# A fused attention and expert kernel: VectorE turns seven more hidden tiles, sums of values replace a matrix of ones, and the first loads are asked for in another order

## The edit

The prologue asks for tiles 0 to 3 of x alone, and for the context after the fourth has landed; TensorE turns those four tiles first, and values follow the queries. VectorE sums the later half of each batch's context positions (`sum_positions`), one product by `wh` makes sums of values (`C`), and one product in `mix` of every even tile adds them in place of four products with ones. VectorE turns the hidden tile in steps 5 to 49 instead of 9 to 46. GpSimd makes the low parts of pieces 9 to 16 of version 1, and ScalarE the high parts in steps 2, 3, 4, 5 and 8.

```diff
@@ -81,7 +81,11 @@
 
 EARLY = 8
 PIECE_AT = {2: (8,), 5: (9,), 8: (10,), 11: (11,), 14: (12,), 16: (13,), 17: (14,), 18: (15,), 19: (16,)}
-TURNS = {s: range(3 * (s - 2), min(3 * (s - 1), NP)) for s in range(2, 8)}
+
+BY_VECTOR = 9
+TURNS = {2: range(0, 3), 3: range(3, 6), 4: range(6, 9), 5: range(9, 14), 8: range(14, NP)}
+
+TURNED_FROM, TURNED_TO = 5, FIRST + ROUTED + 1
 
 
 AT_PLACES = 4 * TILES * D
@@ -190,6 +196,11 @@
     gamma = sb("gamma", [P, D], AT_B + 61952)
     beta = sb("beta", [P, D], AT_B + 64000)
 
+
+    ctx_sums = sb("ctx_sums", [P, HEADS, B], AT_B + 68096)
+    sums = sb("sums", [P, D], AT_B + 66048, F32R)
+    select = sb("select", [P, B], AT_SEL, F32R)
+
     ZT = [sb("ZT_hi", [P, 2, KD, P], AT_Z, F32R), sb("ZT_lo", [P, 2, KD, P], AT_Z + 4096, F32R)]
     QT = sb("QT", [P, HEADS, CHUNK], AT_Z)
     Y = sb("Y", [P, D], AT_Y)
@@ -215,11 +226,11 @@
         return places[:, ROWS + 1:PLACES, :] if c % 2 == 0 else places[:, 0:ROWS, :]
 
     S_bank, ring = banks[0:4], banks[4:8]
-    O_bank, zT_bank, wo_bank, xn_bank, logit_bank = banks[3:5], banks[0:2], (banks[2], banks[6]), banks[5], banks[7]
+    O_bank, zT_bank, wo_bank, xn_bank, logit_bank = (banks[3], banks[5]), banks[0:2], (banks[2], banks[6]), banks[4], banks[7]
 
     x_land = [sem(f"x_land{q}") for q in range(XL)]
     x_again = [sem(f"x_again{q}") for q in range(ROWS)]
-    ctx_in, first_half = [sem(f"ctx_in{q}") for q in range(2)], sem("first_half")
+    ctx_in = [sem(f"ctx_in{q}") for q in range(2)]
     whT_in, wh_in, mask_in, wg_in, wo_in = sem("whT_in"), sem("wh_in"), sem("mask_in"), sem("wg_in"), sem("wo_in")
     gb_in, wr_in, gate_in, ident_in = sem("gb_in"), sem("wr_in"), sem("gate_in"), sem("ident_in")
     pad_zero, ones_set = sem("pad_zero"), sem("ones_set")
@@ -233,20 +244,22 @@
     xn2_ready, xn2_turned, xn2T_ready = sem("xn2_ready"), sem("xn2_turned"), keep["xn2T_ready"]
     xn2_out, pads_set = keep["xn2_out"], keep["pads_set"]
     first_in, first_done = sem("first_in"), sem("first_done")
+    ctx_summed, sums_hi, sums_ready, sums_zero, select_ready = (sem("ctx_summed"), sem("sums_hi"), sem("sums_ready"),
+                                                               sem("sums_zero"), sem("select_ready"))
     logits_done = keep["logits_done"]
 
 
-    plan = [("T", 0), ("V", 0), ("T", 1), ("T", 2), ("T", 3), ("V", 1)]
+    plan = [("T", i) for i in range(4)]
     for c in range(CHUNKS):
         plan += [("Q", c, h) for h in range(HEADS)]
-        plan += [("V", 2), ("V", 3)] if c == 0 else []
+        plan += [("V", i) for i in range(4)] if c == 0 else [("C",)] if c + 1 == CHUNKS else []
         for j in range(4):
             plan += [("T", 4 * c + 4 + j)] if c + 1 < CHUNKS else []
             plan += [("W", 4 * c + j)]
             plan += [("V", 4 * c + 4 + j)] if c + 1 < CHUNKS else []
     fill = {item: r for r, item in enumerate(plan)}
     by_act = {item: n + 1 for n, item in enumerate(x for x in plan if x[0] in "QW")}
-    by_dve = {item: n + 1 for n, item in enumerate(x for x in plan if x[0] in "TV")}
+    by_dve = {item: n + 1 for n, item in enumerate(x for x in plan if x[0] in "TVC")}
 
 
     turns = list(range(TILES))
@@ -277,6 +290,7 @@
         def load_ctx(c):
             if c >= 2:
                 sp.wait_ge(s_done, HEADS * (c - 1))
+                sp.wait_ge(ctx_summed, c - 1)
             sp.dma_start(ctxT(c), io["ctxT"].rearrange("(h p) n -> p h n", p=P)[:, :, c * CHUNK:(c + 1) * CHUNK]
                          ).then_inc(ctx_in[c % 2], 16)
 
@@ -299,12 +313,12 @@
         for i in range(4):
             load_x(i)
 
-        for half, done in ((0, first_half), (1, ctx_in[0])):
-            sp.dma_start(ctxT(0)[:, :, half * S:(half + 1) * S],
-                         io["ctxT"].rearrange("(h p) n -> p h n", p=P)[:, :, half * S:(half + 1) * S]).then_inc(done, 16)
-        sp.dma_start(wg_raw, io["wg"].rearrange("(k p) n -> p k n", p=P)).then_inc(wg_in, 16)
+        sp.wait_ge(x_land[3], 16)
+        load_ctx(0)
+        sp.dma_start(wh[:, :, :], io["wh"]).then_inc(wh_in, 16)
         for i in range(4, XL):
             load_x(i)
+        sp.dma_start(wg_raw, io["wg"].rearrange("(k p) n -> p k n", p=P)).then_inc(wg_in, 16)
         load_ctx(1)
         sp.dma_start(wo_raw, io["wo"].rearrange("(k p) n -> p k n", p=P)).then_inc(wo_in, 16)
         sp.dma_start(mask[:, :, :], io["mask"]).then_inc(mask_in, 16)
@@ -326,6 +340,7 @@
         load_ctx(3)
 
         sp.wait_ge(s_done, HEADS * 3)
+        sp.wait_ge(ctx_summed, CHUNKS)
         for piece in range(EARLY):
             load_first(piece)
         for i in range(ROWS):
@@ -344,6 +359,10 @@
         nc.gpsimd.memset(zeros[:, :], 0.0).then_inc(pad_zero, 1)
         nc.gpsimd.memset(ones[:, :], 1.0).then_inc(ones_set, 1)
         nc.gpsimd.memset(neg_half[:, :], -0.5).then_inc(ones_set, 1)
+        nc.gpsimd.memset(sums[:, :].bitcast(F32), 0.0).then_inc(sums_zero, 1)
+        pool.wait_ge(ident_in, 16)
+        nc.gpsimd.tensor_tensor(select[0:SUMS, :], ident[0:SUMS, 0:B], ident[0:SUMS, SUMS // 2:SUMS // 2 + B],
+                                ALU.add).then_inc(select_ready, 1)
         pool.wait_ge(ones_set, 2)
         for n, slot in enumerate(turns):
             if slot < TILES:
@@ -365,7 +384,6 @@
     def scalar(act):
         act.dma_start(ident[:, :], io["ident"]).then_inc(ident_in, 16)
         act.dma_start(whT[:, :, :], io["whT"]).then_inc(whT_in, 16)
-        act.dma_start(wh[:, :, :], io["wh"]).then_inc(wh_in, 16)
 
         def normalise(i):
             act.wait_ge(bias_ready, i + 1)
@@ -391,10 +409,10 @@
             for k in range(KD):
                 nc.scalar.activation(high[:, k, :], whole[:, k, :], ACT.Copy).then_inc(w_hi, 1)
 
+        normalise(0)
         act.wait_ge(ww_done, HEADS)
         nc.scalar.activation(wwT[0][:, :, :], S_bank[0][:, :].rearrange("p (h d) -> p h d", h=HEADS),
                              ACT.Copy).then_inc(ww_hi, 1)
-        normalise(0)
         normalise(1)
         turned_high(0)
         normalise(2)
@@ -425,6 +443,9 @@
         act.wait_ge(fill_done, fill[("W", 11)] + 1)
         for piece in range(EARLY):
             high_piece(nc, keep, act, piece)
+        act.wait_ge(fill_done, fill[("C",)] + 1)
+        act.wait_ge(sums_zero, 1)
+        nc.scalar.activation(sums[0:B, :], bank_of(("C",))[0:B, :], ACT.Copy).then_inc(sums_hi, 1)
         for j in range(4):
             take_gate(12 + j)
 
@@ -475,10 +496,7 @@
 
         def values(i):
             c = i // 4
-            if i < 2:
-                pe.wait_ge(first_half, 16)
-            else:
-                pe.wait_ge(ctx_in[c % 2], 16 * (c // 2 + 1))
+            pe.wait_ge(ctx_in[c % 2], 16 * (c // 2 + 1))
             for h in range(HEADS):
                 last = nc.tensor.matmul(bank_of(("V", i))[:, h * HD:(h + 1) * HD], ctxT(c)[:, h, columns(i)], wh[:, h, :],
                                         start=True, stop=True)
@@ -513,12 +531,16 @@
                 pe.wait_ge(*taken(plan[fill[item] - 4]))
 
         def mix(i):
+
+            if i % 2 == 0:
+                nc.tensor.matmul(O_bank[0][:, :], select[0:SUMS, i // 2:i // 2 + 1].to_broadcast([SUMS, P]),
+                                 sums[0:SUMS, :], start=True, stop=False, skip_group_check=True)
             for h in range(HEADS):
-                for tc in range(2):
-                    s0 = (i % 2) * P
-                    weights = AT[:, h, s0:s0 + P] if tc == 0 else AT[:, h, S:S + P] if i % 2 else ones[:, :]
+                for tc in range(1 + i % 2):
+                    weights = AT[:, h, tc * P + (i % 2) * P:tc * P + (i % 2) * P + P]
                     last = nc.tensor.matmul(O_bank[i % 2][:, h * HD:(h + 1) * HD], weights,
-                                            V[:, 2 * (i // 2) + tc, h * HD:(h + 1) * HD], start=(tc == 0), stop=(tc == 1))
+                                            V[:, 2 * (i // 2) + tc, h * HD:(h + 1) * HD], start=(i % 2 == 1 and tc == 0),
+                                            stop=(tc == i % 2), skip_group_check=True)
             last.then_inc(o_done, 1)
 
         def keep_busy(times):
@@ -534,27 +556,29 @@
                              stop=True).then_inc(ww_done, 1)
         keep_busy(7)
         pe.wait_ge(ident_in, 16)
-        turn_xn(0)
-        pe.wait_ge(wh_in, 16)
-        values(0)
-        for i in range(1, 4):
-            bank_free(("T", i))
+        for i in range(4):
             turn_xn(i)
-        bank_free(("V", 1))
-        values(1)
         pe.wait_ge(ww_ready, 1)
         for c in range(CHUNKS):
             for h in range(HEADS):
                 bank_free(("Q", c, h))
                 query(c, h)
             if c == 0:
-                for i in range(2, 4):
+                pe.wait_ge(wh_in, 16)
+                for i in range(4):
                     bank_free(("V", i))
                     values(i)
             for h in range(HEADS):
                 scores(c, h)
             if c == 0:
```

(51 more changed lines are left out.)

## What the kernel has to compute

```python
expo = idx[None, :] - idx[:, None]
D = jnp.where(expo[None, :, :] <= 0, gam[:, None, None] ** expo[None, :, :], 0.0)
...
scores = jnp.einsum('bshe,bthe->bhst', Q, K) / jnp.sqrt(jnp.float32(hd))
masked = scores * Dn[None, :, :, :]
A = jnp.maximum(jnp.abs(masked.sum(axis=0)), 1.0)
O = jnp.einsum('hst,bthe->bshe', A, V).reshape(b, s, dim)
...
Y = (O - mu) / jnp.sqrt(var + GN_EPS) * gn_gamma + gn_beta
W = jax.nn.relu(x @ wg_w)
return W * Y @ wo_w
...
# feed forward: one shared expert and the best 2 of 8
u = jnp.einsum('bsd,ehd->bseh', x, ew1)
v = jnp.einsum('bsd,ehd->bseh', x, ew3)
h = jax.nn.silu(u) * v
eo = jnp.einsum('bseh,edh->bsed', h, ew2)
return shared + jnp.einsum('bsed,bse->bsd', eo, gates)
```

## The kernel as it stood

| what | value |
|---|---|
| time, median of 3 (lowest to highest) | 844.68 us (844.37 to 845.49) |
| the profiled execution: its own time, its span | 846.31 us, 844.5 us |
| PE busy (TensorE matmuls), share of the span | 833.9 us, 99% |
| DVE (VectorE) busy | 623.9 us, 74% |
| POOL (GpSimd) busy | 374.2 us, 44% |
| ACT (ScalarE) busy | 260.5 us, 31% |
| PE's share of the chain of work that ended last | 91% |
| DVE transposes of the hidden tile (L1142) | 608, 389 ns each |
| POOL low parts of weights (L885), mean of one | 1276 ns |

### One profiled run, no edit

The page is one execution under the profiler, slowest core; times in us unless marked ns, Lnnn a source line. Parts: engine busy times, 40 slices in busy tenths (PEclk is TensorE's granted clock), DMA queues, the critical chain, the costliest instruction groups (busy, mean ns, idle before and its releaser), DMA issues.

```text
span 844.5 us, 14627 instructions
## 1 busy us (share of the span) xinstructions
PE 833.9 (99%) x4268; PEld 733.5 (87%) x4268; DVE 623.9 (74%) x1380; ACT 260.5 (31%) x585; POOL 374.2 (44%) x463
## 2 busy tenths in 40 slices
PE   7999999999999999999999999999999999999998
PEld 6888889898888888888888888888888888888887
DVE  4543588886585546888888888988888888862785
ACT  4354423334523332222222222222222222222221
POOL 1211013222016629496871949496392680003470
PEclk9999999999999999999999999999999999999999
DMA  9991313332419945355451636454262431114493
GB/s 338 384 363 63 107 56 108 111 102 69 152 45 331 296 175 159 112 159 150 134 161 53 190 106 180 125 161 147 60 200 86 120 119 45 50 51 134 123 292 124
DMA packets 89335, 125.53 MB, mean 149 GB/s; under 512 B 10432, under 2 KB 41280, under 8 KB 89280
## 3 DMA queue, kind: packets, MB, share of 16 engines
q1 hardware_dynamic: 43840, 78.52, 30.2%
q10 hardware_dynamic: 40320, 29.44, 10.9%
q0 software_dynamic: 5120, 16.78, 5.9%
HBM read 87.48 MB, written 37.22 MB: 148 GB/s over the span
## 4 chain that ended last, share of the span: by engine, by line
PE 91%; POOL 3%; DVE 3%; DMA 1%; ACT 1%; issue 1%; SPq 0%; DVEq 0%; ACTq 0%
PE bank L160 46%; PE bank L1050 21%; PE bank L601 5%; PE bank L497 4%; PE pair L520 4%; POOL w L885 2%; PE bank L1053 1%; PE bank L506 1%; PE pair L497 1%; PE bank L623 1%; PE bank L483 1%; PE pair L1038 1%; PE bank L490 1%; DMA places<-in_ctxT 1%; POOL w L875 1%; PE bank L610 1%
## 5 line engine op out<-in xcount | busy, mean ns | idle before, releaser
L160 PE MATMUL bank<-w,xT_hi 128*128 (+2 forms) x1320 | 299.5, 369 | 0.0
L160 PEld LDWEIGHTS bank<-w,xT_hi 128*128 128x128 f32 x1320 | 248.9, 189 | 23.7
L1142 DVE STREAM_TRANSPOSE pair<-hid 32x192 f32<-32x192 f32 x608 | 236.4, 389 | 7.7
L885 POOL TENSOR_TENSOR w<-places,w 128x512 fp32r<-128x512 f32 (+1 forms) x136 | 173.2, 1276 | 0.7
L1050 PE MATMUL bank<-w,hT_hi 128*128 (+1 forms) x540 | 169.0, 394 | 0.0
L160 PE MATMUL bank<-w,xT_lo 128*128 (+2 forms) x660 | 165.3, 372 | 0.1
L985 ACT ACTIVATE hid<-bank 128x228 f32<-128x228 f32 x165 | 59.7, 362 | 310.6 <-DVE pair L1142 133.8
L160 PEld LDWEIGHTS bank<-w,xT_lo 128*128 128x128 f32 x660 | 122.9, 189 | 14.8 <-DVE xT_lo L1149 0.3
L875 POOL CAST w<-places 128x512 fp32r<-128x512 f32 (+1 forms) x128 | 76.3, 604 | 131.3 <-POOLq L911 116.6
L1134 DVE TENSOR_TENSOR hid<-hid,bank 128x228 f32<-128x228 f32 x165 | 63.1, 383 | 89.5 <-ACT hid L985 89.0
L1050 PEld LDWEIGHTS bank<-w,hT_hi 128*128 128x128 f32 x540 | 101.4, 188 | 22.0
(11 more groups left out here) (175 smaller groups left out, 944.9 us busy)
## 6 DMA issues: line engine op xcount, KB each, us to landing
places<-in_w_up SPq DMA_DIRECT2D x100, 256.0 KB, 3.0
places<-in_w_down SPq DMA_DIRECT2D x60, 256.0 KB, 3.0
slot_rows<-zeros SPq DMA_DIRECT2D x13, 768.0 KB, 11.3
xg<-slot_rows ACTq DMA_DIRECT2D x156, 64.0 KB
routed_rows<-out_sb ACTq DMA_DIRECT2D x39, 256.0 KB, 2.7
x_landing<-in_x SPq DMA_DIRECT2D x16, 256.0 KB, 8.2
places<-in_x SPq DMA_DIRECT2D x16, 256.0 KB, 2.8
xn_rows<-xn SPq DMA_DIRECT2D x16, 256.0 KB, 2.1
```

The source lines that it names most:

```text
L160: mm = nc.tensor.matmul(keep["banks"][c][:, 0:n], xT[a][:, k, :], moving, start=(g == 0 and k == 0), stop=(g == 2 and k == KD - 1))
L885: nc.gpsimd.tensor_tensor(part(keep, 1, version % 2, piece - 1), raw(keep, n), part(keep, 0, version % 2, piece - 1).bitcast(F32), ALU.sub ...
L1142: last = nc.vector.transpose(hturn[b * Q:(b + 1) * Q, :, a * Q:(a + 1) * Q], hid[a * Q:(a + 1) * Q, HT:].rearrange("p (k n) -> p k n", n=P ...
```

## A guess before measuring

TensorE, busy 99% of the span and holding 91% of the chain of waits, was taken as the bound. Turns -4.3, sums -1.3, start -2.2 and first mix +2.5 gave -5.3 us, rounded to 840.0 us, range 836.5 to 844.5.

## Measured

About level: a run takes 0.47% more time than it did.

The changed kernel takes 850.02 us (845.29 to 851.43, ten executions) against 845.06 us (844.37 to 845.52) before: ratio 1.0047, 95% interval [1.0032, 1.0062], so it is slower by about 4 us, and outside the forecast range on the far side.

A forecast was written before the change was run, and what follows sets the result against it.

The forecast's parts named there:

- Seven turns move to VectorE, 5.0 us: Feed forward: seven turns of six products, 0.12 us each, leave TensorE; VectorE's estimated 10.4 us fits a step.
- ScalarE's two more pieces in step 5, priced at 0.7 us of stall: Between steps 5 and 6 ScalarE, which already waited 3.84 us, takes two more pieces; with the turns, net -4.3 us.
- First `mix` 2.5 us late: Last chunk: weight pieces wait for the last sum, low parts end about 2 us later; first mix waits about +2.5 us.
- Sums of values, 1.3 us of gain: Eight even tiles lose four 0.12 us products each and gain one of about 0.23 us; about -1.3 us in all.
- Start, 2.2 us of gain: Prologue: x tiles land about 2 us sooner, queries start near 13.3 us, two values move behind them; -2.2 us.
- a way to the other side: First mix waits 6 us, VectorE and ScalarE fall behind in steps 5 to 9: about 847 us; slower's chance 0.09.

The follow-up runs named there:

- a run whose step 6 was the same: Changed kernel with the first eight weight pieces waiting for three of the four sums of positions: 845.83 us, ratio 1.0008 to the kernel before.
- four edited kernels: Changed kernel with weight pieces one sum earlier (1.0008), pieces 11 to 13 in step 6 (1.0010), x tile turned later (1.0026), or the last two together (0.9996).

## Afterwards

### Why the prediction was wrong

The main cause: TensorE got two waits that it did not have before, 1.9 us at the first `mix` and 2.5 us in step 6 of the feed forward, and in the profiled execution it ran partly on its lower clock level for some microseconds behind each. With the weight pieces asked for one sum earlier, three of ScalarE's pieces made a step later and the x tile turned a step later, both waits were gone, and with all else of the change left in the kernel took 843.37 us, ratio 0.9973 [0.9964, 0.9982] to the kernel before, against 850.02 us and 1.0047 with them.

- **Seven turns move to VectorE, 5.0 us.** About right. A step with the turn on TensorE lasts 11.8 us, one without it 11.2 us (307.43 to 318.60 us in the kernel with both waits removed), and 7 x 0.65 is 4.6 us. VectorE also fits into the step, as forecast: with the three pieces and the x tile a step later no wait was left in steps 6 to 9.
- **ScalarE's two more pieces in step 5, priced at 0.7 us of stall.** This step failed, and it is the largest: 4.3 us came back when pieces 11 to 13 were made a step later and the x tile was turned a step later (ratio 0.9996); the pieces alone gave 3.1 us (1.0010). The forecast had seen that ScalarE already waited there. It left out what stands behind that wait: ScalarE took up the last of the three pieces at 290.19 us and the first silu of step 6 only at 290.72 us, and VectorE's product, the low part of the hidden tile and TensorE's down product follow the silu. It also left out that the x tile of the step after next, which VectorE now turns right behind the hidden tile, stands ahead of that product: in the profiled execution VectorE waited 3.00 us for it, and the product started at 293.08 us, 2.0 us after the silu was done. TensorE waited 2.5 us, the 16 down products behind that took 5.3 us instead of 3.7 us, and step 6 took 15.4 us instead of 11.2 us. In a run whose step 6 was the same, but where the x tile came in time, ScalarE's wait alone held TensorE for 1.55 us.
- **First `mix` 2.5 us late.** The mechanism was right: with the pieces asked for after the third sum instead of the fourth, the wait went and 3.3 us came back (1.0008 [0.9994, 1.0023]). The low parts ended 2.95 us later where 2 us were forecast, and TensorE waited 1.9 us. What was not priced is the clock behind the wait: the granted clock fell to 0.66 between 110 and 115 us, and the twelve gate products there took 4.3 us instead of the 2.8 us that they took with the wait removed, about 1.4 us more.
- **Sums of values, 1.3 us of gain.** About right, in part by luck. In the kernel with both waits removed, the stretch from the first `mix` to step 0 is 2.6 us shorter (109.4 us against 112.0 us), and the new product for the sums takes 1.0 us ahead of it: 1.6 us net. Two prices were too low, one on either side: a product with ones cost about twice the 0.12 us that was taken, since each is two entries in the trace, and the product that replaces four of them took 0.42 us, not 0.23 us. The `mix` of an even tile became 0.44 us shorter, 3.5 us for eight; why the stretch gained less was not traced.
- **Start, 2.2 us of gain.** This failed. The queries did start at 13.23 us, as forecast, but the second gate product started at 31.23 us against 31.24 us before. It needs a bank that is emptied only after ScalarE has normalised tiles 6 and 7. VectorE's new sum of the first chunk, 1.21 us, stands ahead of the moments (mean and variance) of tile 6, which started at 26.03 us as before; so the 1.1 us that the first gate had gained were waited away. This is read from the timelines; no run moved that sum. By the last chunk the changed kernel was 0.4 us behind. In four edited kernels it was worse: between the first turn and the first query TensorE has only four turns of about 0.6 us each in 5.3 us, and in their profiles the queries then ran at half clock, 0.43 us apart instead of 0.23 us (all twelve in two of them, eight in the others), and the second gate product started 2.4 to 2.7 us later still. With both waits removed, the two executions that kept the full clock took 840.6 us and 840.7 us, the nine others a median of 843.4 us; none of the nine was profiled. When the gaps were filled with products of ones, all eight executions kept the full clock, but the filling made the stretch from the first turn to the first query 1.8 us longer, and the time stayed at 843.22 us.

Turns and sums gave about the 6.3 us that the forecast had for them: without the two waits and at full clock the span is 838.8 us against 844.5 us, 5.7 us less, with nothing from the start. The forecast had named a way to the other side, a first `mix` 6 us late and VectorE and ScalarE behind in steps 5 to 9, about 847 us, and gave a slower kernel a chance of 0.09. The first `mix` waited 1.9 us and of those steps only step 6 waited. What the forecast lacked was the price of a wait on a TensorE that is busy for 99% of the time: not only the wait, but the slower products behind it. That such a stretch follows in some executions and not in others is in line with the spread of 845.29 to 851.43 us, against 844.37 to 845.52 us before. How the 6.1 us between the slowest execution and the fastest divide among the start, the first `mix` and step 6 was not profiled.

### What to carry to other kernels

When work moves off the busiest engine, follow every wait that the move adds to the engines that take it, in program order: loads awaited by ScalarE ahead of a small activation held TensorE for 1.55 us in one run, and together with a late tile ahead of VectorE's product for 2.5 us in another. Ask for a buffer again as soon as the last reader of that buffer is done, not when all similar readers are; here one semaphore count too many cost 3.3 us. A new wait on a busy TensorE is priced with the slower products that can follow it: here 1.4 us behind a wait of 1.9 us and 1.6 us behind one of 2.5 us.

### What the runs showed of the hardware

A wait of about 2 us was followed by the lower clock in some executions and not in others. At the first `mix` TensorE waited 1.89 us in the changed kernel and the granted clock fell to 0.66 in the next stretch; in the kernel with three pieces and the x tile a step later it waited 1.85 us there, and the four gate products behind it took 1.18 us, as at full clock. The Trainium skill, "TensorE: Matmul & The Clock Gate", section "Part 1: The HAM clock gate", names two levels, 1.2 and 2.4 GHz, with the lower as the default that activity lifts; the query products at 0.43 us and 0.23 us apart under a granted clock of 0.50 and 1.00 agree.

The granted clock shown for the very start did not fit the products there. In the kernel whose start was filled with products of ones, 14 entries of products of ones took 3.19 us at 7.71 us, 0.23 us each, under a granted clock of 1.00; the same 14 took 1.73 us in the changed kernel. The Trainium skill, "TensorE: Matmul & The Clock Gate", section "Seeing it yourself", says that the recorded clock events have been seen to be unreliable; this row agrees.
